# A spectral filter over 16 images: expansions moved ahead of projections, row blocks of 16, and another order of stores and loads

## Chip, cores and metric

One core of one Trainium2 chip. The metric is the device time of one execution in microseconds (us); lower is better.

## The reference, cut to what matters

The input x is 16 images of 256 channels by 128 x 128 in float32, w_in is 16 x 256, w_out 256 x 16.

```python
x_proj = jnp.einsum('mc,bchw->bmhw', w_in, x)               # 16 modes
fs = jnp.fft.fftshift(jnp.fft.fft2(x_proj, norm='ortho'), axes=(-2, -1))
mag_avg = jnp.abs(fs).mean(axis=1)
weighted = (mag_avg * high_mask).reshape(B, -1)
energy = ...                                  # per batch: sums of weighted in 180 bins of angle
...                                           # smooth, find up to two peaks, gain 1.2 / 0.8 / 1.0 per frequency
fs_enh = fs * gain[:, None, :, :]
x_enh = jnp.fft.ifft2(jnp.fft.ifftshift(fs_enh, axes=(-2, -1)), norm='ortho').real
out = jnp.einsum('cm,bmhw->bchw', w_out, x_enh)
return x + out
```

## The kernel before

A batch is one image: 16.8 MB in, 16.8 MB out. It is cut into 16 tiles of 8 rows; a tile holds 2 x 128 channels (k = 0, 1) and is loaded by one DMA of 1 MB into one of 23 slots in SBUF. The sum is written back into the slot, and each of a tile's two halves is stored by a DMA of 0.5 MB. All DMAs are issued by SyncE in one hand-written order (`step`, L331 on): a load waits until both halves of the tile that had its slot are stored, a store until its addition is done. Since 23 is 16 + 7, seven loads of the next batch (0 to 6) need nothing of the old batch's sums; loads 7 to 15 wait for the stores of old tiles 0 to 8.

The work of two batches is interleaved in `stream(old, new)`, which each engine has in its own form, in steps s:

- `project(new, s)` (TensorE, L377): 16 instructions bring the 256 channels of tile s to 16 modes. ScalarE copies the product (L556), `turn_tile` (L388) transposes it, and ScalarE writes it to its place (`write_turned`, L566): to the image, and from tile 8 on to `late_rows`, which VectorE folds into the image (L657, L658). Projection s waits until tile s - 1 is written; a write to `late_rows` waits for the fold ahead of it.
- `filter_rows` (L410) computes rows of the filtered image of the old batch, `copy_rows` (ScalarE, L573) copies them to `y_sb`.
- `expand(old, s)` (L428) brings the 16 modes back to channels for two halves n = 2s and 2s + 1, in three rotating pairs of PSUM banks. It waits until the first addition of the tile expanded before is done. VectorE adds each half to x in its slot (L664).
- `keep_warm` (L394) is products that nobody reads, so that TensorE isn't idle. `WARM_BEFORE` says how many stand ahead of a projection.

Projections 0 and 1 of a batch stand ahead of `stream`. After projection 15 come, in this order, the transforms (L472, L481, L492), the sums of magnitudes and bins, the choice of the gain, its product with the spectrum, the back transform (L526), the first `filter_rows` and then expansion 0 of what is now the old batch.

A block of rows is what one `filter_rows`/`copy_rows` produces: before, 32 rows in 4 blocks, computed in two parts. The matmuls of an expansion each use 32 rows of the array, four of them side by side.

Of the kernel before, what the change touches and what calls it, by code (L numbers as in the profile page):

```python
# [18 lines left out]
P = 128  # L19
# [16 lines left out]
WARM_BEFORE = {10: 8, 11: 12, 12: 14, 13: 16, 14: 18, 15: 18}  # L36
PAIRS = 2 * TILES
BLOCKS = 4
BLOCK_TILES = TILES // BLOCKS
BROWS = H // BLOCKS  # L40
CHUNK = 4
ROWS_AT = {0: (1, 0), 1: (1, 1), 4: (2, 0), 5: (2, 1), 8: (3, 0), 9: (3, 1)}
# [3 lines left out]
FIRST_STORES = 6  # L46
# [66 lines left out]
def row_order():  # L113

    h = np.arange(H // 2).reshape(BLOCKS // 2, 2, BANDS, CHUNK)
    return h.transpose(0, 3, 2, 1).reshape(-1)
# [41 lines left out]
def spectral_filter(nc, x, w_in_t, w_out_t, mats, theta, bin_counts, reach, out):  # L158
# [7 lines left out]
    with ExitStack() as ctx:  # L166
# [39 lines left out]
        y_sb = [room[:, 512 * s:512 * s + 512] for s in range(2)]  # L206
# [32 lines left out]
        yp = ps[:, 7, :].rearrange("p (i n) -> p i n", i=CHUNK)  # L239
# [73 lines left out]
        def _(sp):  # L313
# [17 lines left out]
            def step(b):  # L331
# [4 lines left out]
                for t in range(TILES):  # L336
                    if b.number > 0 and t >= SPARE:
                        due = min(FIRST_STORES + NK * (t - SPARE), NEEDED)
# [25 lines left out]
        def _(pe):  # L364
# [32 lines left out]
            def filter_rows(b, block, part):  # L397

                if part == 0:
                    if block == 0:  # L400
                        pe.wait_ge(v_copied, b.at(GROUPS, GROUPS))
                    else:
                        pe.wait_ge(y_copied, b.at(BLOCKS, block))
                late = block >= BLOCKS // 2
                half_block = BLOCKS - 1 - block if late else block
                for i in range(CHUNK // 2 * part, CHUNK // 2 * part + CHUNK // 2):
# [5 lines left out]
                if part == 1:  # L412
                    mm.then_inc(y_ready, 1)

            def expand(b, s):

                block = ORDER[2 * s][0] // BLOCK_TILES
                pe.wait_ge(y_copied, b.at(BLOCKS, block + 1))
                if s > 0:
                    pe.wait_ge(added, b.at(PAIRS, 2 * s - 1))  # L420
                for n in (2 * s, 2 * s + 1):
                    t, k = ORDER[n]
                    for i in range(2):
                        chunk = 2 * (t % BLOCK_TILES) + i
                        stands = 2 * BANDS - 1 - chunk if block >= BLOCKS // 2 else chunk
                        g, e = stands % BANDS, stands // BANDS
                        rows = slice(BAND * g, BAND * g + BAND)
                        mm = nc.tensor.matmul(expanded[n % 3][:, i, :], w_out_sb[rows, e, P * k:P * k + P],  # L428
                                              y_sb[block % 2][rows, :], start=True, stop=True,
                                              tile_position=(BAND * g, 0), skip_group_check=True)  # L430
# [367 lines left out]
```

## Time and profile before

| | |
|---|---|
| median of 3 runs | 1501.88 us (1498.26 to 1504.47) |
| the profiled execution's own time | 1505.56 us |
| its span, first to last instruction | 1503.8 us |
| TensorE, VectorE, ScalarE busy | 87%, 59%, 25% of the span |
| packets on the SyncE queue | 92.9% of 16 DMA engines' span |
| moved | 540.81 MB, mean 360 GB/s |
| mean granted TensorE clock | 0.984 |

The profile is of one execution. Busy shares are means over the whole span; since the same engine is bound in one part of a batch and idle in another, the single batches have to be looked at.

### The profile page before, as it was taken

The numbers are of one execution on the slowest core, as the hardware profiler recorded it, in microseconds if no ns is written. First come the engines' busy times: TensorE is split into PE (matmuls) and PEld (weight loads), VectorE is DVE, ScalarE is ACT, GpSimd is POOL, SyncE is SP. The second block draws the span as 40 slices with busy tenths as digits, with TensorE's granted clock in tenths as the row PEclk, the third lists the DMA queues.
The fourth block names the chain that finished last, engine by engine and source line by source line (L and its number), as shares of the span: only waits on it lengthen the run. The fifth ranks groups of instructions, "written<-read, shape, count | busy, mean of one in ns | idle before, by whom it ended". The sixth has DMA issues, their size and how long they took to land.

```text
span 1503.8 us, 30506 instructions
## 1 busy us (share of the span) xinstructions
PE 1308.9 (87%) x13320; PEld 827.3 (55%) x13320; DVE 892.5 (59%) x1477; ACT 368.5 (25%) x897; POOL 0.2 (0%) x4
## 2 busy tenths in 40 slices
PE   7888889888888888989988988888989888898865
PEld 3655647455474655646556474654746556474642
DVE  0365665746647565565656647476575656657466
ACT  2322223222232222222221232221222222222200
POOL 0000000000000000000000000000000000000000
PEclk9999999999999999999999999999999999999976
DMA  9869999998999989999999999999999999998938
GB/s 363 333 248 387 354 395 383 340 380 338 388 371 381 384 334 389 368 390 384 342 386 340 386 397 354 387 340 385 362 385 382 339 387 353 395 382 330 390 125 330
DMA packets 144596, 540.81 MB, mean 360 GB/s; under 512 B 12752, under 2 KB 13136, under 8 KB 144336
## 3 DMA queue, kind: packets, MB, share of 16 engines
q1 hardware_dynamic: 144464, 538.86, 92.9%
q8 instruction: 106, 1.74, 0.5%
q14 instruction: 26, 0.21, 0.0%
HBM read 270.38 MB, written 268.44 MB: 358 GB/s over the span
## 4 chain that ended last, share of the span: by engine, by line
PE 43%; DMA 36%; DVE 13%; ACT 4%; issue 2%; SPq 2%; DVEq 0%
DMA out<-x_slots 20%; DMA x_slots<-in_x 16%; PE ps L428 12%; PE ps L377 8%; DVE x_slots L664 7%; PE ps L410 4%; PE ps L526 4%; PE ps L394 3%; PE ps L388 3%; PE ps L472 3%; PE ps L481 2%; PE ps L492 2%; ACT spectrum L624 1%; PE ps L516 1%; ACT image L566 1%
## 5 line engine op out<-in xcount | busy, mean ns | idle before, releaser
L664 DVE TENSOR_TENSOR x_slots<-ps,x_slots 128x1024 f32<-128x1024 f32 x512 | 603.2, 1220 | 317.2 <-PE ps L428 317.2
L377 PE MATMUL ps<-x_slots,w_in_sb 128*32 128x256 f32 x4096 | 275.0, 385 | 101.5 <-DMA x_slots<-in_x 73.8
L428 PE MATMUL ps<-room,w_out_sb 32*128 32x512 f32 x2048 | 299.3, 654 | 31.1 <-DVE x_slots L664 29.0
L394 PE MATMUL ps<-mats_sb 128*128 128x256 bf16 x2168 | 283.7, 274 | 4.3 <-DMA mats_sb<-in_mats 4.3
L394 PEld LDWEIGHTS ps<-mats_sb 128*128 128x128 bf16 x2168 | 206.5, 98 | 50.2 <-issue 19.3
L377 PEld LDWEIGHTS ps<-x_slots,w_in_sb 128*32 128x32 f32 x4096 | 112.7, 109 | 205.1 <-DMA x_slots<-in_x 88.3
L556 ACT COPY projected<-ps 128x256 f32<-128x256 f32 x256 | 95.2, 372 | 510.0 <-PE ps L377 510.0
L428 PEld LDWEIGHTS ps<-room,w_out_sb 32*128 32x128 f32 x2048 | 83.0, 186 | 132.0 <-issue 113.2
L410 PE MATMUL ps<-mats_sb,spectrum 128*128 128x128 f32 x1024 | 139.6, 282 | 14.0 <-ACT spectrum L624 9.6
L410 PEld LDWEIGHTS ps<-mats_sb,spectrum 128*128 128x128 f32 x1024 | 124.7, 193 | 48.0 <-issue 29.5
L388 PEld LDWEIGHTS ps<-mats_sb,projected 128*128 128x128 f32 x512 | 51.6, 141 | 176.8 <-ACT projected L556 164.1
L388 PE MATMUL ps<-mats_sb,projected 128*128 128x128 f32 x512 | 112.6, 302 | 9.8 <-ACT projected L556 9.8
L657 DVE TENSOR_TENSOR image<-image,late_rows 128x128 f32<-128x128 f32 x128 | 36.3, 284 | 79.8 <-ACT late_rows L566 79.8
L682 DVE TENSOR_TENSOR image<-image 128x260 f32<-128x260 f32 x64 | 27.2, 425 | 93.7 <-ACT image L598 93.7
L566 ACT COPY late_rows<-ps 128x128 f32<-128x128 f32 x128 | 50.3, 393 | 121.9 <-PE ps L388 121.9
L566 ACT COPY image<-ps 128x128 f32<-128x128 f32 x128 | 49.0, 383 | 121.1 <-PE ps L388 121.1
L573 ACT COPY room<-ps 128x512 f32<-128x512 f32 x64 | 37.5, 586 | 150.9 <-PE ps L410 150.9
L526 PE MATMUL ps<-mats_sb,spectrum 128*128 128x128 f32 x512 | 63.8, 285 | 10.3 <-DVE spectrum L763 10.0
L526 PEld LDWEIGHTS ps<-mats_sb,spectrum 128*128 128x128 f32 x512 | 61.2, 199 | 13.6 <-issue 6.7
L472 PE MATMUL ps<-mats_sb,image 128*64 128x130 f32 x1024 | 60.3, 276 | 9.3 <-DVE image L658 9.3
L472 PEld LDWEIGHTS ps<-mats_sb,image 128*64 128x64 f32 x1024 | 56.4, 137 | 13.7 <-DVE image L658 13.7
L481 PE MATMUL ps<-image,mats_sb 128*128 128x260 f32 x256 | 61.1, 389 | 0.0
(55 smaller groups left out, 661.9 us busy)
## 6 DMA issues: line engine op xcount, KB each, us to landing
x_slots<-in_x SPq DMA_DIRECT2D x256, 1024.0 KB, 12.6
out<-x_slots SPq DMA_DIRECT2D x512, 512.0 KB, 10.0
bin_counts_sb<-in_bin_counts SPq DMA_DIRECT2D x1, 1139.2 KB, 18.7
mats_sb<-in_mats SPq DMA_DIRECT2D x1, 482.0 KB, 3.5
w_out_sb<-in_w_out_t SPq DMA_DIRECT2D x8, 16.0 KB, 11.8
theta_sb<-in_theta SPq DMA_DIRECT2D x1, 65.0 KB, 10.9
reach_sb<-in_reach SPq DMA_DIRECT2D x1, 65.0 KB, 11.4
w_in_sb<-in_w_in_t SPq DMA_DIRECT2D x1, 16.0 KB, 3.2
```

The source lines that it names most:

```text
L377: mm = nc.tensor.matmul(pj[BAND * j:BAND * j + BAND, :], w_in_sb[:, k, :], xs[:, b.slot(t), k, 2 * W * rows:2 * W * rows + 2 * W], start=( ...
L388: mm = nc.tensor.transpose(tr[:, to, :], pc[:, W * r:W * r + W], matrix["ident"])
L394: nc.tensor.matmul(ps[:, bank, 0:C], idle[:, 0:P], idle, start=True, stop=True, skip_group_check=True)
L410: mm = nc.tensor.matmul(yp[:, i, :], turned_rows[:, sine, half_block, rows, :], table, start=(sine == 0), stop=(sine == 1), skip_group_che ...
L428: mm = nc.tensor.matmul(expanded[n % 3][:, i, :], w_out_sb[rows, e, P * k:P * k + P], y_sb[block % 2][rows, :], start=True, stop=True, til ...
L472: mm = nc.tensor.matmul(half[g][64 * d:64 * d + 64, m // 2, place], xt[:, MG * g + m, 64 * d:64 * d + 64], table, start=True, stop=True, t ...
L481: mm = nc.tensor.matmul(spec[g][:, c], matrix["fold"], half_done[:, MG * g:MG * g + MG, c, :], start=True, stop=True, skip_group_check=True)
L526: mm = nc.tensor.matmul(back_h[g][:, m, :], spectrum[:, MG * g + m, 1:1 + P], matrix["back_h"], start=True, stop=True, skip_group_check=True)
L556: nc.scalar.copy(pc[:], pj).then_inc(pc_copied, 1)
L566: nc.scalar.copy(rows, src).then_inc(xt_written, 1)
L573: nc.scalar.copy(y_sb[block % 2].rearrange("p (i n) -> p i n", i=CHUNK), yp).then_inc(y_copied, 1)
L664: nc.vector.tensor_tensor(rows, expanded[n % 3], rows, ALU.add).then_inc(added, 1)
```

## The change

Six things change together. In steps 9, 10 and 11 two tiles are expanded instead of one, in step 12 the last, and none in steps 13 to 15 (`EXPANDS`). An expansion is cut in two halves of columns, with 4 products of 256 columns each instead of 4 of 512 in all; with a transpose of the new batch in the step, it stands between the two halves of the step's first expansion. Blocks have 16 rows instead of 32: 8 blocks, `filter_rows` in one part, four places in `y_sb`. Blocks 1 to 7 are filtered behind expansions 0, 2, 4, ... 12. The products that keep TensorE busy go from 8 to 18 ahead of projections 10 to 15 to 16 ahead of projection 8 and 4 ahead of 12 to 15; they stand behind the wait for the turned tile now. SyncE issues eight half stores ahead of load 7 instead of six, and then three ahead of each load instead of two, until the 19 stores that the loads need are out.

```diff
--- before.py
+++ after.py
@@ -33,17 +33,20 @@
 PARTS = 3
 
 AHEAD = 2
-WARM_BEFORE = {10: 8, 11: 12, 12: 14, 13: 16, 14: 18, 15: 18}
+WARM_BEFORE = {8: 16, 12: 4, 13: 4, 14: 4, 15: 4}
+
+EXPANDS = [(s,) for s in range(9)] + [(9, 10), (11, 12), (13, 14), (15,), (), (), (), ()]
 PAIRS = 2 * TILES
-BLOCKS = 4
+BLOCKS = 8
 BLOCK_TILES = TILES // BLOCKS
 BROWS = H // BLOCKS
-CHUNK = 4
-ROWS_AT = {0: (1, 0), 1: (1, 1), 4: (2, 0), 5: (2, 1), 8: (3, 0), 9: (3, 1)}
+CHUNK = 2
+ROWS_AT = {BLOCK_TILES * (block - 1): block for block in range(1, BLOCKS)}
 
 ORDER = [(t + i, k) for t in range(0, TILES, 2) for k in range(NK) for i in range(2)]
 ADDED = {pair: n + 1 for n, pair in enumerate(ORDER)}
-FIRST_STORES = 6
+FIRST_STORES = 8
+STORES_PER_LOAD = 3
 NEEDED = max(ADDED[t, k] for t in range(TILES - SPARE) for k in range(NK))
 
 HIGH_RATIO, ALPHA, BETA = 0.3, 1.2, 0.8
@@ -112,8 +115,8 @@
 
 def row_order():
 
-    h = np.arange(H // 2).reshape(BLOCKS // 2, 2, BANDS, CHUNK)
-    return h.transpose(0, 3, 2, 1).reshape(-1)
+    h = np.arange(H // 2).reshape(BLOCKS // 2, BANDS, 2, CHUNK)
+    return h.transpose(0, 3, 1, 2).reshape(-1)
 
 
 def transform_tables():
@@ -203,7 +206,7 @@
 
         GW = MG * HW_
         room = sb("room", [P, 2 * 512])
-        y_sb = [room[:, 512 * s:512 * s + 512] for s in range(2)]
+        y_sb = [room[:, 256 * s:256 * s + 256] for s in range(4)]
         parts = sb("magnitude_parts", [P, PARTS * HW_ + BAND - PARTS], BF16)
         small = sb("small", [P, 4])
         top = sb("top", [P, 8])
@@ -236,7 +239,7 @@
         expanded = [ps[:, 2 * n:2 * n + 2, :] for n in range(3)]
         pj = ps[:, 6, 0:2 * W]
         tr = ps[:, 6, 2 * W:4 * W].rearrange("p (r n) -> p r n", r=2)
-        yp = ps[:, 7, :].rearrange("p (i n) -> p i n", i=CHUNK)
+        yp = ps[:, 7, 0:CHUNK * W].rearrange("p (i n) -> p i n", i=CHUNK)
 
 
 
@@ -335,7 +338,7 @@
                 issued = 0
                 for t in range(TILES):
                     if b.number > 0 and t >= SPARE:
-                        due = min(FIRST_STORES + NK * (t - SPARE), NEEDED)
+                        due = min(FIRST_STORES + STORES_PER_LOAD * (t - SPARE), NEEDED)
                         for n in range(issued, due):
                             store(b.before(), n)
                         issued = due
@@ -394,62 +397,67 @@
                     nc.tensor.matmul(ps[:, bank, 0:C], idle[:, 0:P], idle, start=True, stop=True,
                                      skip_group_check=True)
 
-            def filter_rows(b, block, part):
-
-                if part == 0:
-                    if block == 0:
-                        pe.wait_ge(v_copied, b.at(GROUPS, GROUPS))
-                    else:
-                        pe.wait_ge(y_copied, b.at(BLOCKS, block))
+            def filter_rows(b, block):
+
+                if block == 0:
+                    pe.wait_ge(v_copied, b.at(GROUPS, GROUPS))
+                else:
+                    pe.wait_ge(y_copied, b.at(BLOCKS, block))
                 late = block >= BLOCKS // 2
                 half_block = BLOCKS - 1 - block if late else block
-                for i in range(CHUNK // 2 * part, CHUNK // 2 * part + CHUNK // 2):
+                for i in range(CHUNK):
                     rows = CHUNK - 1 - i if late else i
                     for sine in range(2):
                         table = matrix["back_w" if not sine else "late_sine_back_w" if late else "sine_back_w"]
                         mm = nc.tensor.matmul(yp[:, i, :], turned_rows[:, sine, half_block, rows, :], table,
                                               start=(sine == 0), stop=(sine == 1), skip_group_check=True)
-                if part == 1:
-                    mm.then_inc(y_ready, 1)
-
-            def expand(b, s):
-
-                block = ORDER[2 * s][0] // BLOCK_TILES
-                pe.wait_ge(y_copied, b.at(BLOCKS, block + 1))
-                if s > 0:
-                    pe.wait_ge(added, b.at(PAIRS, 2 * s - 1))
+                mm.then_inc(y_ready, 1)
+
+            def expand(b, s, half):
+
+                block = s // BLOCK_TILES
+                if half == 0:
+                    pe.wait_ge(y_copied, b.at(BLOCKS, block + 1))
+                    if s > 0:
+                        pe.wait_ge(added, b.at(PAIRS, 2 * s - 1))
                 for n in (2 * s, 2 * s + 1):
                     t, k = ORDER[n]
-                    for i in range(2):
-                        chunk = 2 * (t % BLOCK_TILES) + i
+                    for bank in range(2):
+                        chunk = BANDS * (t % BLOCK_TILES) + 2 * bank + half
                         stands = 2 * BANDS - 1 - chunk if block >= BLOCKS // 2 else chunk
-                        g, e = stands % BANDS, stands // BANDS
+                        g, e = divmod(stands, 2)
                         rows = slice(BAND * g, BAND * g + BAND)
-                        mm = nc.tensor.matmul(expanded[n % 3][:, i, :], w_out_sb[rows, e, P * k:P * k + P],
-                                              y_sb[block % 2][rows, :], start=True, stop=True,
-                                              tile_position=(BAND * g, 0), skip_group_check=True)
-                    mm.then_inc(ex_ready, 1)
+                        columns = slice(CHUNK * W * half, CHUNK * W * half + CHUNK * W)
+                        mm = nc.tensor.matmul(expanded[n % 3][:, bank, columns],
+                                              w_out_sb[rows, e, P * k:P * k + P], y_sb[block % 4][rows, :],
+                                              start=True, stop=True, tile_position=(BAND * g, 0),
+                                              skip_group_check=True)
+                    if half == 1:
+                        mm.then_inc(ex_ready, 1)
 
             def stream(old, new):
 
                 if old:
                     keep_warm(10, 5)
-                    filter_rows(old, 0, 0)
-                    filter_rows(old, 0, 1)
+                    filter_rows(old, 0)
                     keep_warm(5, 5)
                 ahead = AHEAD if old else 0
                 for s in range(TILES + 1 if new else TILES):
-                    if old and s < TILES:
-                        expand(old, s)
+                    pairs = EXPANDS[s] if old else ()
+                    if pairs:
+                        expand(old, pairs[0], 0)
                     if old and new and ahead <= s - 1:
                         turn_tile(new, s - 1)
-                    if old and s in ROWS_AT:
-                        filter_rows(old, *ROWS_AT[s])
+                    for e in pairs:
+                        if e != pairs[0]:
+                            expand(old, e, 0)
+                        expand(old, e, 1)
+                        if e in ROWS_AT:
+                            filter_rows(old, ROWS_AT[e])
                     if new and ahead <= s < TILES:
                         if old and s in WARM_BEFORE:
-                            if old:
-                                pe.wait_ge(y_copied, old.at(BLOCKS, BLOCKS))
-                            keep_warm(WARM_BEFORE[s])
+                            pe.wait_ge(xt_written, new.at(TILES, s))
+                            keep_warm(WARM_BEFORE[s], 6)
                         project(new, s)
                         if not old:
                             keep_warm(2)
@@ -567,10 +575,10 @@
 
             def copy_rows(b, block):
                 act.wait_ge(y_ready, b.at(BLOCKS, block + 1))
-                if block >= 2:
-
-                    act.wait_ge(ex_ready, b.at(PAIRS, 2 * BLOCK_TILES * (block - 1)))
-                nc.scalar.copy(y_sb[block % 2].rearrange("p (i n) -> p i n", i=CHUNK), yp).then_inc(y_copied, 1)
+                if block >= 4:
+
+                    act.wait_ge(ex_ready, b.at(PAIRS, NK * BLOCK_TILES * (block - 3)))
+                nc.scalar.copy(y_sb[block % 4].rearrange("p (i n) -> p i n", i=CHUNK), yp).then_inc(y_copied, 1)
 
             def stream(old, new):
                 if old:
@@ -579,8 +587,9 @@
                 for s in range(TILES + 1 if new else TILES):
                     if old and new and ahead <= s - 1:
                         write_turned(new, s - 1)
-                    if old and s in ROWS_AT and ROWS_AT[s][1] == 1:
-                        copy_rows(old, ROWS_AT[s][0])
+                    for e in EXPANDS[s] if old else ():
+                        if e in ROWS_AT:
+                            copy_rows(old, ROWS_AT[e])
                     if new and ahead <= s < TILES:
                         copy_projected(new, s)
                         if not old:
@@ -664,11 +673,15 @@
                     nc.vector.tensor_tensor(rows, expanded[n % 3], rows, ALU.add).then_inc(added, 1)
 
                 for s in range(TILES + 1 if new else TILES):
-                    if old and s < TILES:
-                        add(2 * s)
-                        add(2 * s + 1)
+                    pairs = EXPANDS[s] if old else ()
+                    for e in pairs[0:1]:
+                        add(2 * e)
+                        add(2 * e + 1)
                     if new and TILES // 2 <= s - 1:
                         fold(s - 1)
+                    for e in pairs[1:]:
+                        add(2 * e)
+                        add(2 * e + 1)
 
             def copy_spectrum(g):
```

## Rows read from the trace of the kernel before

**Rows 1.** The head of the profile page.

```profile
span 1503.8 us, 30506 instructions
```

**Rows 2.** Windows: length, busy us of each engine (instructions), clock, DMA share, GB/s.

```profile
639.00:650.00 11.00, 9.88 (x108) 5.24 (x110) 8.32 (x8) 3.24 (x8) 0.00 (x0) 1.00 1.00 332
650.00:679.00 29.00, 24.75 (x256) 13.19 (x250) 19.37 (x25) 5.93 (x15) 0.00 (x0) 1.00 1.03 415
679.00:684.00 5.00, 5.00 (x57) 2.86 (x52) 2.76 (x4) 0.85 (x3) 0.00 (x0) 1.00 0.84 209
...
719.50:723.30 3.80, 3.35 (x29) 2.10 (x31) 1.60 (x2) 0.58 (x1) 0.00 (x0) 1.00 0.10 40
...
86.30:1359.50 1273.20, 1129.05 (x11662) 718.77 (x11662) 779.56 (x1289) 321.42 (x784) 0.00 (x0) 1.00 0.96 370
...
1453.40:1503.80 50.40, 31.17 (x160) 13.01 (x160) 36.41 (x31) 1.76 (x3) 0.00 (x0) 0.69 0.83 333
```

**Rows 3.** Timeline of SyncE's queue: start us, us, line; first stores of two batches.

```profile
632.42 6.54 SPq L329 DMA_DIRECT2D out<-x_slots  x6
...
722.96 0.36 SPq L329 DMA_DIRECT2D out<-x_slots  x1
```

**Rows 4.** One load of line L323, the first behind the batch's first stores.

```profile
L323 SPq DMA_DIRECT2D x_slots<-in_x x1: 452/452/452, 639.0 to 639.0; - x1
...
DMA to landing us min/median/max: 8.5/8.5/8.5
```

**Rows 5.** Chain of waits ahead of the last projections: start us, us, what.

```profile
669.66 8.66 DMA x_slots<-in_x
...
685.29 1.97 PE ps L394 x18
```

**Rows 6.** Chain of waits around the first expansions of the next batch.

```profile
717.80 2.07 PE ps L410 x16
...
719.89 0.59 ACT room L573
...
720.53 1.15 PE ps L428 x8
...
723.07 1.14 PE ps L428 x8
...
730.08 0.14 issue
```

**Rows 7.** Timeline of step 8, all engines, up to the next expansion.

```profile
653.49 0.31 PEld L428 LDWEIGHTS ps<-room,w_out_sb 32*128 32x128 f32 x8 [0.41 <-issue]
653.49 1.14 PE L428 MATMUL ps<-room,w_out_sb 32*128 32x512 f32 x8
...
654.57 0.44 PE L388 MATMUL ps<-mats_sb,projected 128*128 128x128 f32 x2
654.67 2.36 DVE L664 TENSOR_TENSOR x_slots<-ps,x_slots 128x1024 f32<-128x1024 f32 x2 [0.72 <-PE ps L428]
...
654.84 1.05 PE L410 MATMUL ps<-mats_sb,spectrum 128*128 128x128 f32 x8
...
655.83 1.07 PE L377 MATMUL ps<-x_slots,w_in_sb 128*32 128x256 f32 x16
656.83 0.31 PEld L428 LDWEIGHTS ps<-room,w_out_sb 32*128 32x128 f32 x8 [0.41 <-issue]
```

**Rows 8.** Timeline behind projection 15, all engines.

```profile
687.19 1.07 PE L377 MATMUL ps<-x_slots,w_in_sb 128*32 128x256 f32 x16
687.22 0.28 DVE L657 TENSOR_TENSOR image<-image,late_rows 128x128 f32<-128x128 f32 x1
687.42 0.29 DVE L658 TENSOR_TENSOR image<-image,late_rows 128x128 f32<-128x128 f32 x1
...
688.75 0.44 PE L388 MATMUL ps<-mats_sb,projected 128*128 128x128 f32 x2 [0.49 <-ACT projected L556]
...
689.23 0.39 ACT L566 COPY late_rows<-ps 128x128 f32<-128x128 f32 x1 [0.53 <-PE ps L388]
```

## The prediction, made before the changed kernel ran

> **What bounds the kernel now.** I read the head of the page, then the windows of one batch, SyncE's rows, one landing, the chain of waits, and single steps in the timeline. Take the batch whose first half store is issued at 632.42; the next one's is at 722.96 [rows 3], so a batch takes 90.54 us, and 14 of them take 1273.2, 90.94 each [rows 2]. The windows show the 16 DMA engines nearly always busy, but not at one rate: 415 GB/s at best, 332 in 639 to 650, 209 in 679 to 684, 40 in the 3.8 us before the first store [rows 2]. At 415 a half store (0.524 MB) takes 1.26 us, and the 64 half-store units of a batch would take 81. The first slow stretch follows the first load behind the first stores (8.5 us to landing [rows 4]), the second is where SyncE issues the last load only after store 18 has landed, with one load queued ahead. The third is the wait for the new batch's first sum.
>
> The chain of waits shows the loop: it goes through a load (8.66) to projection 13, then TensorE alone through projections 14 and 15, eighteen warm-ups ahead of each [rows 5], the transforms, the first filtered rows, expansion and addition [rows 6], and back through expansions to the queue. From first store to projection 15 are 687.19 - 632.42 = 54.77 us [rows 3, 8]; from there to the next first store 722.96 - 687.19 = 35.77. The queue rules the first part up to load 15, computation the second. The question is what the change makes of each. Times "at" below count from the first store; expansion 0 starts 2.43 ahead of it (720.53 and 722.96 [rows 3, 6]).
>
> **Part 1, blocks of 16 rows: -1.1 us a batch.** From the first filter to the first expansion it is 720.53 - 717.80 = 2.73 now [rows 6]. The filter's instructions go from 16 to 8; eight span 1.05 with 0.28 for the last, so they start 0.11 apart [rows 7]: -0.89. The copy goes from 0.59 [rows 6] to 0.38, an estimate from L566's 0.39 for half of it [rows 8]: -0.21. Left are 1.63; the five warm-ups behind the filter end sooner, at 0.89 + 0.55 + 0.10. The later filters have the same eight instructions as a part had before, seven instead of six of them. The one behind expansion 0 still fits in the wait for an addition; the one in step 2 doesn't. Second part: 35.77 - 1.10 = 34.67.
>
> **Part 2, the split expansions.** A burst of 8 occupies 653.49 to 654.57 = 1.07 [rows 7]. Its four row groups run together, so it is two rounds of 512 columns; by the filter's rate (128 columns in 0.11) a round is 0.43 to 0.44, which leaves 0.21 for filling and emptying the array, paid once a burst. The eight loads of weights are over after 0.31, while the first round still streams, so later rounds get theirs for nothing. Two halves back to back are four rounds of 256 and again 1.07. With the turn between them the 0.21 is paid twice: 0.64 each. The turn takes 654.57 to 654.84 = 0.28 [rows 7], with its own emptying (0.1, what 655.83 - 654.84 = 0.99 has above eight filter products of 0.11) 0.37. So expansion and turn take 1.65 where they took 1.35. The Trainium skill (TensorEngine Tiling (Array Packing), Key Properties) says that changing the tiling mode drains the engine; the trace agrees, by that 0.1. Bounds of the extra: 0 to 0.3 a tile.
>
> The wait inside a step: expansion s+1 waits for the first addition of tile s. Without a turn that is 723.07 - 720.53 = 2.54 from expansion to expansion [rows 6]. The addition needs both halves; the turn between them and the second filling push it by 1.65 - 1.07 = 0.58: 3.12. It then starts 1.18 + 0.58 = 1.76 behind its expansion's start (653.49 to 654.67 [rows 7]). Steps now: 0 and 1: 2.54 each. Step 2 (filter, projection, no turn): 1.07 + 0.89 + 0.15 for switching and refilling + 1.00 (655.83 to 656.83 [rows 7]) = 3.11. Steps 3, 5, 7: 3.12. Steps 4 and 6, TensorE's own work with a filter: 1.65 + 0.89 + 0.15 + 1.00 = 3.69. Step 8 the same with 16 warm-ups at 1.97/18 = 0.109 each [rows 5]: 3.69 + 1.75 = 5.44. Expansion 9 starts 30.37 after expansion 0, at 27.9; before it was at 656.83 - 632.42 = 24.4 [rows 3, 7]. So it is 3.5 us later. Half of it is the warm-ups, which stand ahead of projection 8 on TensorE: they begin at 25.1, just when load 8 lands by part 4, and what hides them if it is late is only that wait.
>
> **Part 3, two tiles a step.** Steps 9 and 10: 3.12 to the second expansion, then 1.07 + 0.89 + 0.15 + 1.00 = 3.11: 6.23 each. Step 11 has no filter; there VectorE ends last: two pairs of additions (2.36 a pair [rows 7]) with a fold (0.28 and 0.20 more [rows 8]) between and the 0.14 of issue [rows 6] give 5.8. Expansion 15 starts at 30.37 + 18.26 = 48.63. Its projection 12 waits for the turn's copy and four warm-ups (0.44 and 0.10 of switching): 0.64 + 0.48 + 0.40 + 0.14 + 0.54 = 2.2 later. Steps 13 to 15 have no expansion to lie under the copies: projection to turn 688.75 - 687.19 = 1.56, to the copy 0.48, the copy 0.40, issue 0.14 [rows 6, 8], warm-ups 0.54: 3.12 each; in step 13 the copy into late_rows also waits 0.3 for fold 11, behind additions 30 and 31. Together 11.8. Projection 15 starts at 48.63 + 11.8 - 2.43 = **58.0**, against 54.77. Additions 19 to 31 are all done by then, so SyncE issues the remaining 13 stores without a wait.
>
> **Part 4, the queue.** Eight stores ahead, then three per load. Expansion 3 starts at 5.8 and store 7's addition ends at 5.8 + 1.76 + 2.36 = 9.9, so load 7 is issued at 10.3 instead of 6.6, again into a nearly empty queue: 8.5 to landing [rows 4] gives 18.8. In units of a half store load 7 is the 10th, load 8 the 15th, 9 the 20th, 10 the 25th, 11 the 29th, 15 the 37th. By 1.26 a unit they land at 25.1, 31.4, 37.8, 42.8 and 52.9 (store 18, the last that a load needs, is issued at 30.9, and the queue gets to it at 39). Store 18 (27th) lands with loads 11 to 14 still queued, so the stretch of 209 GB/s goes: some 2.5 us given back. But the projections come at 21.0 (7), 26.9 (8), 33.2 (9), 39.4 (10), 44.6 (11), 58.0 (15), each behind its load. The queue stops being the bound in that part, and its gain goes into the idle stretch before the first store, which grows from 3.8 to about 6.
>
> **The sum.** A batch: 58.0 + 34.67 = 92.6. Fourteen make 1296.4, against 1273.2: +23.2. First batch -1.1, the last turn-over +2.1, the final stream (additions 2.54 a tile either way) 0. The profiled execution's 1505.56 (span 1503.8 [rows 1]) becomes 1529.8; it lies 3.7 above the median of the runs, so I forecast **1526 us**, 1.6% slower.
>
> **Rivals.**
> *The queue leads, faster.* If TensorE's steps up to 11 are at least 3.6 us shorter than summed (no price for the split, the warm-ups in a wait for load 8) and load 7 lands nearer the old 15.1 than 18.8 (say 17), load 11 lands at 41.0, projection 15 13.4 later (58.0 - 44.6) at 54.4, a batch takes 89.1: 15 x -1.9 = **1473**. For it: the lost 209 GB/s stretch is real and part 1 is certain. Against it: the steps are the trace's own rows. 0.2.
> *It cancels.* The split costs nothing but the rest holds: 0.3 less in thirteen tiles would take 2 to 3 us off, but load 11 at 42.8 then binds: 56.2 + 34.7 = 90.9, **1501**. 0.17.
> *Weights loaded in the open.* With four rounds a tile, rounds 3 and 4 may wait for their weights, 0.11 each: 0.2 in 14 tiles, 95.5 a batch, **1570**. For it: rows have only two rounds. Against: the 0.31 above. The Trainium skill (TensorE: Matmul & The Clock Gate, Part 3, The mechanism) says loads overlap running products only in another row group; the trace shows them overlapping in the same four. 0.05.
> *The clock falls.* TensorE now rests about 1 us in each of steps 12 to 15; the final stream, busy 31.17 of 50.4, has a granted clock of 0.69 [rows 2]. A fall in half the batches, 2 us each, gives **1541**. 0.08.
> The forecast itself (1511 to 1538): 0.5.
>
> **Numbers.** Under 0.5% (7.5 us) a measurement of this kernel can't tell from no change. Faster 0.20 (the first rival), same 0.17 (the second), slower 0.63 (the others). The likeliest's own range is 1511 to 1538; with the rivals of both signs, 1476 to 1545.
>
> **What would show it.** Right: expansion to expansion 3.1 in steps 3, 5, 7 and 3.7 in 4 and 6; projection 8 behind 16 warm-ups without a wait for its load; projections 12 to 15 3.1 apart with no DMA wait; projection 15 at 58; an idle queue of 6 us before each first store. Wrong: projections 9 to 15 released by loads, first stores 89 to 90 us apart, or expansions with turns no dearer than 1.35.

## The result and the profile after

The changed kernel takes 1538.98 us (median of 8 runs, 1533.8 to 1541.18), beside 1500.94 for the kernel before (8 runs). The ratio is 1.0246 with a 95% interval of 1.0225 to 1.0267: slower, as forecast, but by half as much again: 2.5% for 1.6%. It is 1 us above the range that the forecast gave for itself (1511 to 1538) and inside the wider one (1476 to 1545). The profiled execution took 1538.48, its span is 1536.7 against 1503.8 [rows 1].

The summary of the chain of waits, first of the page before, then of the page after, shows what kind of change it was:

```profile
PE 43%; DMA 36%; DVE 13%; ACT 4%; issue 2%; SPq 2%; DVEq 0%
```

```profile
PE 65%; DVE 24%; ACT 5%; issue 3%; SPq 2%; DMA 1%; DVEq 0%; ACTq 0%
```

Transfers have left the chain; TensorE and VectorE, waiting for each other, fill it. The costliest groups say it again (busy us, mean ns | idle before, releaser), before and after:

```profile
L377 PE MATMUL ps<-x_slots,w_in_sb 128*32 128x256 f32 x4096 | 275.0, 385 | 101.5 <-DMA x_slots<-in_x 73.8
L428 PE MATMUL ps<-room,w_out_sb 32*128 32x512 f32 x2048 | 299.3, 654 | 31.1 <-DVE x_slots L664 29.0
```

```profile
L431 PE MATMUL ps<-room,w_out_sb 32*128 32x256 f32 x4096 | 342.7, 422 | 127.5 <-DVE x_slots L673 127.5
L380 PE MATMUL ps<-x_slots,w_in_sb 128*32 128x256 f32 x4096 | 275.1, 386 | 5.2 <-DMA x_slots<-in_x 5.2
```

Projections (L377, now L380) waited 74 us for loads, now 5; expansions (L428, now L431) waited 29 us for additions, now 127.5, and are busy 43 us longer.

One batch again, the seventh. Its first store, that of the next batch, and the landings of loads 7 and 15 (to compare with [rows 3] and [rows 4]):

```profile
645.92 0.36 SPq L332 DMA_DIRECT2D out<-x_slots  x1
...
738.83 0.36 SPq L332 DMA_DIRECT2D out<-x_slots  x1
...
L326 SPq DMA_DIRECT2D x_slots<-in_x x1: 469/469/469, 656.3 to 656.3; - x1
...
DMA to landing us min/median/max: 7.9/7.9/7.9
...
L326 SPq DMA_DIRECT2D x_slots<-in_x x1: 368/368/368, 687.0 to 687.0; - x1
...
DMA to landing us min/median/max: 12.7/12.7/12.7
```

So 92.91 us lie between first stores, where it was 90.54. Load 7 lands at 656.3 + 7.9 - 645.9, 18.2 by the unrounded times, and load 15 at 687.0 + 12.7 - 645.9 = 53.8.

The chain of waits in steps 3 and 4, and around step 9 (to compare with [rows 6]):

```profile
651.81 0.64 PE ps L431 x8
652.46 0.37 PE ps L391 x2
652.83 0.66 PE ps L431 x8
653.48 0.02 issue
653.50 1.24 DVE x_slots L673
654.74 0.14 issue
654.88 0.71 PE ps L431 x8
...
671.45 1.75 PE ps L397 x16
673.21 1.00 PE ps L380 x16
...
682.20 1.24 DVE x_slots L673
```

Each line is one link. A product in float32 stands as two instructions in these rows, so the x8 of half an expansion are its four products. Expansion 3 is 0.64, turn 0.37, second half 0.66, then an addition (1.24) for which expansion 4 waits; projection 3, 1.00 long, lies beside it, so TensorE is idle for some 0.5 of that. Ahead of projection 8 stand the sixteen products, 1.75, on the chain.

The end of the first part in the timeline (to compare with [rows 8]):

```profile
694.73 1.07 PE L380 MATMUL ps<-x_slots,w_in_sb 128*32 128x256 f32 x16
...
697.13 0.39 ACT L574 COPY late_rows<-ps 128x128 f32<-128x128 f32 x1 [0.89 <-DVE image L667]
...
698.12 1.07 PE L380 MATMUL ps<-x_slots,w_in_sb 128*32 128x256 f32 x16
...
701.14 1.07 PE L380 MATMUL ps<-x_slots,w_in_sb 128*32 128x256 f32 x16
...
704.16 1.07 PE L380 MATMUL ps<-x_slots,w_in_sb 128*32 128x256 f32 x16
```

Projections 12 to 15, none of which waits for a load: 3.39, 3.02, 3.02 apart. The copy into `late_rows` between the first two is released by VectorE's fold. Projection 15 is at 704.16 - 645.92 = 58.2, and the first store of the next batch 34.67 later.

Windows after (to compare with [rows 2]):

```profile
656.30:664.00 7.70, 7.29 (x89) 4.07 (x82) 5.20 (x5) 1.95 (x6) 0.00 (x0) 1.00 0.99 293
664.00:687.00 23.00, 19.79 (x234) 11.99 (x236) 16.41 (x18) 4.64 (x13) 0.00 (x0) 1.00 1.03 409
687.00:699.70 12.70, 8.95 (x111) 4.27 (x107) 8.49 (x13) 2.52 (x7) 0.00 (x0) 1.00 1.02 413
...
734.40:739.10 4.70, 4.03 (x41) 3.25 (x45) 1.82 (x3) 1.05 (x3) 0.00 (x0) 1.00 0.00 0
...
84.20:1394.10 1309.90, 1108.06 (x12698) 729.04 (x12698) 780.02 (x1289) 329.27 (x841) 0.00 (x0) 0.99 0.91 360
...
1491.00:1536.70 45.70, 26.14 (x288) 19.13 (x288) 36.42 (x31) 2.42 (x7) 0.00 (x0) 0.87 0.92 368
```

The queue runs at 409 to 413 GB/s through to load 15; the stretch of 209 GB/s is gone. But load 15 lands at 53.8, hardly sooner than before (over the fourteen full batches it is 54.1 on average, against 54.8): the slower start (eight stores paced by additions, then 293 GB/s behind the first load) used up what the end gave back. And 4.7 us at no traffic stand ahead of the next first store.

Fourteen batches take 1309.9 us, 93.56 each, and not 14 x 92.91 = 1300.7. Six of them are 93.9 to 94.5. In each of the six the granted clock fell once to half (from 2.4 to 1.2 GHz) for 3.4 us: twice some 3 us after the first store, and at 31.5, 37.8, 37.9 and 44.2. Here is the one at 37.9, behind a stretch in which TensorE waited for additions (length, busy us of each engine, clock, DMA share, GB/s):

```profile
306.30:309.50 3.20, 1.79 (x22) 0.92 (x26) 1.93 (x3) 0.72 (x2) 0.00 (x0) 1.00 1.01 402
309.50:312.90 3.40, 3.40 (x24) 2.74 (x20) 2.85 (x5) 0.00 (x0) 0.00 (x0) 0.50 1.03 422
```

In batches without a fall expansions 2, 10, 12 and 14 start at 2.66, 31.35, 37.65 and 43.94, each behind a wait of some 1.4 us for an addition, and every fall begins within 0.6 us of one of these starts. But the same waits stand in all fourteen batches, and eight had no fall; what picks the batch is not shown.

Of the 32.9 us between the spans, 36.7 are in these fourteen batches, 3.1 in the last turn-over, -2.1 before the first store and -4.7 in the final stream (where the granted clock is 0.87 instead of 0.69 [rows 2]).

### The profile page after: what moved, and what is told of

Its sections match the earlier page's. It is cut to its first block, busy times and chain, and to the rows that moved or that the text cites. A ratio compares the mean times of both kernels' runs of the same rounds, so it can differ in the third digit from the quotient of the medians.

```text
span 1536.7 us, 33078 instructions
## 1 busy us (share of the span) xinstructions
PE 1279.9 (83%) x14558; PEld 844.1 (55%) x14558; DVE 893.0 (58%) x1477; ACT 377.6 (25%) x961; POOL 0.2 (0%) x4
## 4 chain that ended last, share of the span: by engine, by line
PE 65%; DVE 24%; ACT 5%; issue 3%; SPq 2%; DMA 1%; DVEq 0%; ACTq 0%
PE ps L431 20%; DVE x_slots L673 15%; PE ps L380 9%; PE ps L412 8%; PE ps L391 5%; PE ps L397 5%; PE ps L534 4%; PE ps L480 4%; PE ps L489 4%; PE ps L500 4%; ACT spectrum L633 2%; ACT late_rows L574 2%; PE ps L524 2%; SPq L326 2%; PE ps L512 1%
## 5 line engine op out<-in xcount | busy, mean ns | idle before, releaser
L431 PE MATMUL ps<-room,w_out_sb 32*128 32x256 f32 x4096 | 342.7, 422 | 127.5 <-DVE x_slots L673 127.5
L431 PEld LDWEIGHTS ps<-room,w_out_sb 32*128 32x128 f32 x4096 | 180.6, 186 | 250.0 <-issue 246.1
L380 PE MATMUL ps<-x_slots,w_in_sb 128*32 128x256 f32 x4096 | 275.1, 386 | 5.2 <-DMA x_slots<-in_x 5.2
L397 PE MATMUL ps<-mats_sb 128*128 128x256 bf16 x1358 | 192.4, 275 | 31.4 <-ACT late_rows L574 27.1
L397 PEld LDWEIGHTS ps<-mats_sb 128*128 128x128 bf16 x1358 | 123.0, 98 | 80.9 <-ACT late_rows L574 42.6
L412 PE MATMUL ps<-mats_sb,spectrum 128*128 128x128 f32 x1024 | 153.9, 295 | 13.9 <-ACT spectrum L633 13.1
L380 PEld LDWEIGHTS ps<-x_slots,w_in_sb 128*32 128x32 f32 x4096 | 107.8, 109 | 104.9 <-issue 43.7
L412 PEld LDWEIGHTS ps<-mats_sb,spectrum 128*128 128x128 f32 x1024 | 129.3, 198 | 57.8 <-issue 39.4
L581 ACT COPY room<-ps 128x256 f32<-128x256 f32 x128 | 47.7, 372 | 345.1 <-PE ps L412 345.1
L534 PE MATMUL ps<-mats_sb,spectrum 128*128 128x128 f32 x512 | 63.7, 284 | 21.7 <-DVE spectrum L776 21.7
L534 PEld LDWEIGHTS ps<-mats_sb,spectrum 128*128 128x128 f32 x512 | 60.7, 198 | 26.1 <-DVE spectrum L776 19.4
```

Source lines behind the costliest of these rows:

```text
L380: mm = nc.tensor.matmul(pj[BAND * j:BAND * j + BAND, :], w_in_sb[:, k, :], xs[:, b.slot(t), k, 2 * W * rows:2 * W * rows + 2 * W], start=( ...
L397: nc.tensor.matmul(ps[:, bank, 0:C], idle[:, 0:P], idle, start=True, stop=True, skip_group_check=True)
L412: mm = nc.tensor.matmul(yp[:, i, :], turned_rows[:, sine, half_block, rows, :], table, start=(sine == 0), stop=(sine == 1), skip_group_che ...
L431: mm = nc.tensor.matmul(expanded[n % 3][:, bank, columns], w_out_sb[rows, e, P * k:P * k + P], y_sb[block % 4][rows, :], start=True, stop= ...
L534: mm = nc.tensor.matmul(back_h[g][:, m, :], spectrum[:, MG * g + m, 1:1 + P], matrix["back_h"], start=True, stop=True, skip_group_check=True)
```

## The experiments

Eleven kernels, each profiled, and timed beside the kernel before; every ratio below is to that. Times within a batch count from its first store, and the fourteen full batches are those between the first stores of batches 1 and 15.

**1. Without the products ahead of projection 8.**

```diff
-WARM_BEFORE = {8: 16, 12: 4, 13: 4, 14: 4, 15: 4}
+WARM_BEFORE = {12: 4, 13: 4, 14: 4, 15: 4}
```

> The changed kernel without the 16 products ahead of projection 8. Theory (TensorE's chain of expansions, filters and projections sets the first part of a batch): expansion 9 comes up to 1.75 us sooner, but load 8 landed 26.2 us after the first store and projection 8 would then be ready at 25.6, so 0.6 of it becomes a wait for the load; about 1.1 us a batch less, 91.8 between first stores, 1522 us. Rival (the queue sets it): nothing, 1539. Rival (the products keep the clock up): more falls of the clock and no gain, 1539 or more.

1516.09 us, ratio 1.0106 (1.0064 to 1.0148): 23 less than the changed kernel. Batches without a fall of the clock are 91.4 to 93.2; in the one I read, projection 8 is at 25.5, when load 8 lands, and projection 15 at 56.8. Without a fall a batch takes 92.0 on average, 0.9 less than with the products, and 1.5 less at best. The clock falls in four full batches instead of six, at 42 to 43. The theory holds (the gain is 23 us where it had 17), the two rivals don't.

**2. Expansions in one piece, the turn behind them.**

```diff
                     if pairs:
                         expand(old, pairs[0], 0)
+                        expand(old, pairs[0], 1)
                     if old and new and ahead <= s - 1:
                         turn_tile(new, s - 1)
                     for e in pairs:
                         if e != pairs[0]:
                             expand(old, e, 0)
-                        expand(old, e, 1)
+                            expand(old, e, 1)
```

> The changed kernel with both halves of every expansion back to back and the turn behind them. Theory (two halves around a turn pay filling and emptying twice and hold back the addition): steps 3, 5, 7 go from 3.14 to 3.07, steps 4 and 6 from 3.74 to 3.33 or 3.4, the steps with two tiles from 6.3 to 5.65; up to 2.7 us a batch, of which loads 9 to 11 (ready 1.1 to 1.4 ahead of their projections now) let about 1.5 through: 91.4 a batch, 1515 us. Rival (the split is free): 1539.

1501.47 us, ratio 0.9998 (0.9972 to 1.0025): 37 us less than the changed kernel, as much as the whole change had lost. The matmuls are the same in number and size; only their order has changed. Two bursts of its timeline, one step apart:

```profile
555.72 1.15 PE L431 MATMUL ps<-room,w_out_sb 32*128 32x256 f32 x16
...
556.80 0.44 PE L391 MATMUL ps<-mats_sb,projected 128*128 128x128 f32 x2
...
558.79 1.15 PE L431 MATMUL ps<-room,w_out_sb 32*128 32x256 f32 x16
```

Sixteen instructions of 256 columns take 1.08 from their start to the turn, what eight of 512 took (1.07 [rows 7]), and a step 3.07. In its page the group of expansions is busy 298.9 us, not 342.7:

```profile
L431 PE MATMUL ps<-room,w_out_sb 32*128 32x256 f32 x4096 | 298.9, 406 | 86.7 <-DVE x_slots L674 85.6
```

Projection 15 is at 55.7 instead of 58.2 in one batch without a fall (55.3 to 56.6 over the eight such), 2.5 sooner where I had expected 1.5: the stores leave sooner too, and loads 9 to 11, which I had held fixed, land 0.5 to 0.7 sooner.

Two things of this run change the reading. Projection 11 now starts within 0.1 us of load 11's landing in all fourteen batches, so without the split the loads of the new order lead again. And the clock still falls in six of them, each time some 3 us after the first store, behind the wait ahead of expansion 2; they take 92.0 on average, the other eight 90.6.

**3. The old order of stores in the changed kernel.**

```diff
-FIRST_STORES = 8
-STORES_PER_LOAD = 3
+FIRST_STORES = 6
+STORES_PER_LOAD = 2
```

> The changed kernel with six stores first and then two per load, as before. Theory (the queue no longer sets anything in the first part): loads 7 to 12 land 3 to 7 us sooner relative to the first store, nobody waits for them, the stretch of some 210 GB/s ahead of load 15 comes back, and the time stays within 0.5% of 1539. Rival (the new order is a gain that hides inside a loss): load 15 comes after projection 15 is due and it gets slower, 1550 or more.

1538.21 us, ratio 1.0254 (1.0214 to 1.0294): the same as the changed kernel. Load 11 lands at 36.0 on average instead of 43.9 and nobody takes advantage. Seven batches are 92.9, seven 94.5. So in the changed kernel TensorE and VectorE set the period by themselves.

**4. Products in the waits for additions.**

```diff
+            REST = {2: 8, 10: 8, 12: 8, 14: 8, 15: 4}
+            def rest(b, s):
+                pe.wait_ge(added, b.at(PAIRS, 2 * s - 2))
+                keep_warm(REST[s], 2 * (2 * s % 3))
...
+                        if pairs[0] in REST:
+                            rest(old, pairs[0])
                         expand(old, pairs[0], 0)
...
+                            rest(old, e)
                             expand(old, e, 0)
```

> The changed kernel with eight products that nobody reads in TensorE's waits for an addition ahead of expansions 2, 10, 12 and 14, and four ahead of 15. Theory (the batches of 94.5 instead of 92.9 are the ones in which the granted clock fell, and it fell because TensorE waited there): no falls in the 14 full batches, all of them 92.9, about 9 us less in sum, 1530. Rival (the falls have nothing to do with these waits): as many 94.5 as now, 1539; if the products delay the expansions, more.

1528.81 us, ratio 1.0189 (1.015 to 1.0229). All fourteen full batches are 92.9, and the clock stays whole in them:

```profile
86.30:1387.00 1300.70, 1160.79 (x13202) 765.55 (x13202) 779.20 (x1289) 329.25 (x841) 0.00 (x0) 1.00 0.92 363
```

36 more products a batch made the kernel 10 us faster. The falls, 9 us in sum, came from these waits.

**5. Blocks of 16 rows alone, in the kernel before.** From the changed kernel, with:

```diff
-EXPANDS = [(s,) for s in range(9)] + [(9, 10), (11, 12), (13, 14), (15,), (), (), (), ()]
+EXPANDS = [(s,) for s in range(16)] + [()]
-ROWS_AT = {BLOCK_TILES * (block - 1): block for block in range(1, BLOCKS)}
+ROWS_AT = {0: 1, 1: 2, 4: 3, 5: 4, 8: 5, 9: 6, 10: 7}
-WARM_BEFORE = {8: 16, 12: 4, 13: 4, 14: 4, 15: 4}
+WARM_BEFORE = {11: 12, 12: 14, 13: 16, 14: 18, 15: 18}
-FIRST_STORES = 8
-STORES_PER_LOAD = 3
+FIRST_STORES = 6
+STORES_PER_LOAD = 2
```

and the edit of experiment 2. The warm-ups stand behind the wait for the last block's `y_copied` again and use the old buffer, as in the kernel before.

> The kernel before with blocks of 16 rows alone (one tile a step, expansion in one piece ahead of the turn, old order of stores and loads, old warm-ups except that filter block 7 takes the place of the eight ahead of projection 10). Theory (the part from projection 15 to the next first store is computation alone and gets 1.1 us shorter): 89.4 a batch, 1485 us. Rival (the queue sets the period, the shorter part only fills its idle stretch): 1501.

1486.33 us, ratio 0.9904 (0.9869 to 0.994). Fourteen batches take 1256.7, 89.8 each against 90.9, and from projection 15 to the next first store it is 34.67, as in the changed kernel. Projection 15 starts at 55.1 on average in both. This part of the change is a gain of 15 us, and all of it is the shorter way to the first store.

**6. The new order of stores alone, in the kernel before.**

```diff
-FIRST_STORES = 6
+FIRST_STORES = 8
-                        due = min(FIRST_STORES + NK * (t - SPARE), NEEDED)
+                        due = min(FIRST_STORES + 3 * (t - SPARE), NEEDED)
```

> The kernel before with eight stores first and then three per load, nothing else. Theory (three stores per load delay loads 7 to 12 more than the full queue ahead of load 15 gives back): load 11 lands at 43 to 44 after the first store instead of 36.0, and from projection 11 on TensorE needs 17 us with the old warm-ups: projection 15 at 60 instead of 54.8, 96 a batch, 1585 us. Rival (what the order is for: no starved queue ahead of load 15): load 15 1 to 2.5 us sooner, 1465 to 1490.

1572.74 us, ratio 1.0468 (1.0439 to 1.0496), 95.6 a batch. Load 11 of one batch, whose first store is at 565.5:

```profile
L323 SPq DMA_DIRECT2D x_slots<-in_x x1: 1312/1312/1312, 593.5 to 593.5; - x1
DMA to landing us min/median/max: 14.0/14.0/14.0
```

It lands at 42.0 where it was 36. Over the fourteen full batches load 15 lands at 52.8 on average, 2.0 sooner than in the kernel before, and projection 15 starts at 59.8 instead of 55.1, since the expansions and up to 18 warm-ups a step still stand behind load 11: it is 17.0 from projection 11 to 15. The clock also falls in thirteen of the fourteen; the batch without a fall takes 94.8, so most of the 4.6 a batch is the order itself. The order is a loss by itself. In the changed kernel projections 11 and 15 are 13.2 apart, and 14.0 in the quickest batch of the next run, which has four warm-ups and one tile a step: so most of what makes the order bearable there is that the warm-ups are fewer, and not that tiles are expanded ahead of the late loads.

**7. One tile a step in the changed kernel.**

```diff
-EXPANDS = [(s,) for s in range(9)] + [(9, 10), (11, 12), (13, 14), (15,), (), (), (), ()]
+EXPANDS = [(s,) for s in range(16)] + [()]
```

> The changed kernel with one tile expanded in every step. Theory (in the new order of stores loads 9 to 15 land at 32.4, 38.5, 43.6 ... 53.8 after the first store, so two tiles a step cost little): projection 11 at 43.6, projection 15 at 57.4 instead of 58.2, about 92.1 a batch, 1527 us. Rival (the steps with two tiles, bound by the additions, are the loss): projection 15 with load 15 at 54, 89 a batch, 1480.

1542.67 us, ratio 1.0278 (1.0221 to 1.0334): a miss, 16 us over what I expected, but the rival's 1480 is further off. The loads land where expected (43.4 for load 11, 53.9 for 15), and the batches are 92.4 to 96.1: the clock falls in every full batch, beginning 31 to 46 after the first store (once at 3) and for up to 10 us. TensorE now waits for loads there with nothing to do, 86.7 us in all beside the 5.2 of the changed kernel:

```profile
L380 PE MATMUL ps<-x_slots,w_in_sb 128*32 128x256 f32 x4096 | 288.2, 401 | 88.9 <-DMA x_slots<-in_x 86.7
```

Two tiles a step were not the loss: the quickest batches here are 92.4 to 92.6, at most 0.5 under the changed kernel's 92.9. That the new waits bring the falls is likely, but not tried here.

**8 and 9. Blocks of 16 rows, store 18 two loads sooner, fewer warm-ups.** From experiment 5:

```diff
-                        due = min(FIRST_STORES + STORES_PER_LOAD * (t - SPARE), NEEDED)
+                        due = (6, 8, 10, 12, 14, 17, 19, 19, 19)[t - SPARE]
-WARM_BEFORE = {11: 12, 12: 14, 13: 16, 14: 18, 15: 18}
+WARM_BEFORE = {11: 12, 12: 12, 13: 12, 14: 4, 15: 4}
```

> Blocks of 16 rows as in the run with blocks alone; six stores first, two per load, but three ahead of load 12 and two ahead of load 13, so that store 18 lands with loads 13 and 14 still queued; warm-ups 12, 12, 12, 4, 4 ahead of projections 11 to 15. Theory (the starved queue ahead of load 15 and the 18 warm-ups each hold the last projections back by 1 to 1.5): load 13 at 47.2, load 15 at 52.3, projection 15 at 53.4, 88.1 a batch, 1465 us. Rival (the starved stretch comes with any switch from mixed traffic to loads alone): load 15 at 53.8 as ever, 88.5 to 89.4 a batch from the blocks and the warm-ups alone, 1475 to 1485.

1472.82 us, ratio 0.9816 (0.9793 to 0.9839): the fastest of all, 1.8% faster than the kernel before, with 89.06 a batch on average. The gain is there, the forecast landing isn't: load 15 was to land at 52.3. Of the two reasons that I gave the runs don't say which carries more. On average it lands at 54.0, where it was 54.5 in experiment 5 and 54.8 in the kernel before, and projection 15 starts at 54.4 instead of 55.1; in all three it starts within 0.3 to 0.6 of the landing. The new order and the fewer warm-ups came together, and I didn't part them. The second has the same order and 12, 14, 16, 12, 4 products:

> As the run best1, with 12, 14, 16, 12 and 4 warm-ups ahead of projections 11 to 15 instead of 12, 12, 12, 4, 4. In best1 the granted clock fell in 12 of 14 batches, 42 to 44 us after the first store, in the wait for load 12. Theory (a fall there costs part of the following two steps): no falls, projection 15 at 53.5 to 54 with load 15, 88.0 to 88.3 a batch, 1460 to 1465 us. Rival (the falls lie in waits for loads and cost nothing): 88.7 a batch as in best1, 1472.

1477.77 us, ratio 0.9827 (0.9797 to 0.9857), not to be told from the first, with 89.4 a batch. Six full batches have a fall of the clock instead of the first's eleven (my expectation said twelve), at no gain; those six take 89.5 on average, the other eight 89.4. A fall while TensorE waits for load 12 costs nothing that these runs can tell. The rival was right.

**10. Loads sooner still.** From experiment 9:

```diff
-                        due = (6, 8, 10, 12, 14, 17, 19, 19, 19)[t - SPARE]
+                        due = (4, 6, 9, 11, 14, 16, 19, 19, 19)[t - SPARE]
```

> As best2, with the first loads sooner: four stores ahead of load 7, then 6, 9, 11, 14, 16 and 19 in all ahead of loads 8 to 13. Theory (the slow stretch 8 to 16 us after the first store comes from load 7 entering a queue that holds only stores paced by the additions; with loads in it sooner the queue is full sooner): loads 7 to 15 land 1 to 2 us sooner, projection 15 at 52.5 to 53, 87.2 a batch, 1450 us. Rival (the slow stretch follows the first load wherever it stands): 0.5% or less from best2.

1543.79 us, ratio 1.0269 (1.0238 to 1.03): over 6% above what I expected, and not in the rival's way either. SyncE's queue in one batch shows why:

```profile
564.90 2.10 SPq L332 DMA_DIRECT2D out<-x_slots  x3
576.29 0.39 SPq L326 DMA_DIRECT2D x_slots<-in_x  x1
```

Load 9 needs store 6 (counted from 0), the first of the three in the first row, which I had put behind load 8 in the queue. SyncE stood still for over 9 us at load 9 until that store landed, with two stores behind it in flight. Load 7 lands sooner, as meant, but load 9 at 28.2 on average instead of 25.9, and load 15 at 58.0 instead of 54.1. In this queue a load should not stand close behind the store it waits for.

**11. The changed kernel with three parts taken back:** experiments 1, 2 and 3 in one.

> The changed kernel with three of its parts taken back: no products ahead of projection 8, expansions in one piece ahead of the turn, old order of stores. What is left are the blocks of 16 rows, two tiles a step in steps 9 to 11, and four warm-ups ahead of projections 12 to 15. Theory (two tiles a step neither cost nor gain when the loads set the pace: projections wait for loads 9 to 15 again): projection 15 with load 15 at 54 to 54.5, 89 a batch, 1480 to 1490 us, some more if the clock falls in the waits for loads. Rival (the steps with two tiles are a loss of their own): above 1500.

1483.56 us (1468.66 to 1490.68), ratio 0.9837 (0.9781 to 0.9893). Eight full batches are 88.9 to 89.7; six are 91.2 to 92.5, in which the clock falls 54.5 to 56 after the first store, when the last load has landed and the way to the next first store begins, for up to 7 us. One of the eight has a fall at 3.2 and takes 89.6 all the same. The wide spread of the runs goes with the clock: the slowest had a mean granted clock of 0.979, the fastest 0.994. With loads in the lead again, two tiles a step with four warm-ups and one tile a step with the old warm-ups (experiment 5, ratio 0.9904) can't be told apart.

## Why the prediction was right

Direction, mechanism and most terms held; the size was 1.6% where 2.5% came, 1 us outside the forecast's own range. The term that was mis-sized is the clock, put at nothing in the sum.

- **The queue gives way to computation in the first part.** Right: 74 us of waits for loads became 5, and experiment 3 moved load 11 by 8 us for nothing.
- **Part 1, -1.1 a batch.** Right: 34.67 forecast, 34.67 measured in the profile, and experiment 5 has it without the split, the pairing and the new order.
- **Part 2, the split.** Right in the profile: 0.64, 0.37, 0.66 for 0.64, 0.37, 0.64; expansion 4 starts 3.14 after 3 (3.12), expansion 9 at 28.2 (27.9). Experiment 2 shows that it is the largest loss, 37 us: without it the change is worth nothing either way. That the rest comes to zero is a balance: blocks of 16 rows gain 15 us (experiment 5), and the new order together with the products ahead of projection 8 costs some 24, since taking these back as well gives 0.9837 (experiment 11) for 0.9998. The split works in two ways, by 43 us more of TensorE's time and by holding the addition back for which the next expansion waits. The price of 0.3 a tile was at the upper end of its bounds and fits.
- **The warm-ups ahead of projection 8.** 1.75 on the chain, as said; taken out, 1.5 of it comes back at best and 0.9 on average, since load 8 lands just then and the later loads come within reach.
- **Part 3.** Expansion 9 to 11 took 6.30 (6.23), 13 to 15 5.80 (5.8), projection 15 at 58.2 (58.0). That two tiles a step aren't a loss of their own is shown by experiments 7 and 11.
- **Part 4.** Load 7 at 18.2 (18.8), load 11 at 43.6 (42.8), load 15 at 53.8 (52.9); a gap without traffic of 4.7 ahead of the store (about 6).
- **The period: 92.91 for 92.6.** So the forecast's own sum is short by 0.3 a batch, 4 us. Most of it is the filter burst behind an expansion, 1.09 for 0.89 + 0.15, which puts expansion 9 at 28.2; and 58.0 + 34.67 is 92.67, not 92.6.
- **What was mis-sized: the clock.** It stood among the rivals, at 0.08, as a thing that might happen instead of the forecast; it came on top of it. Six of fourteen batches, 1.6 each (one 1.0), 9 us in sum. I had put it in steps 12 to 15, where it never fell in the full batches. It fell behind the waits ahead of expansions 2, 10, 12 and 14, which my own sum had: 1.4 us of idleness each. Experiment 4 shows it. That rival's 1541 is nearer to the measured time than my 1526, but by luck: it had about the right size, in the wrong place.
- **The rest.** The last turn-over came out 3.1 instead of 2.1 longer; there too the clock falls once more, 31.6 after the first store, and in experiment 4, without that fall, it is 2.0 longer. The final stream is 4.7 shorter, which I had at nothing, and the first store 2.1 sooner instead of 1.1. What sets the final stream's length was not tried; the clock is at half for 31.0 us of it before and for 12.1 after. Together: 14 x 0.3 for the period, 9.2 for the clock, 1.0 for the turn-over, -1.0 for the first store and -4.7 for the final stream are 8.7, and the profiled execution is 1538.48 where 1529.8 was summed. It is luck that the final stream's 4.7 took back what the period was short. The medians are 38 apart and the profiled executions 33: I took 3.7 off for the profiled execution of before standing above its median, and the one of after stands 0.5 below its own. So of the 13 us between 1526 and 1538.98, 8.7 are terms of the sum and 4.2 this step.

The rivals: no cancelling (the split is dear), no weights loaded in the open (sixteen instructions of 256 columns in one piece take 1.08, as eight of 512 do). The Trainium skill (TensorE: Matmul & The Clock Gate, Part 3, The mechanism) says that "LDWEIGHTS overlaps with in-flight MATMULs only when row_grp differs"; by that sentence alone experiment 2 would have had about 1.3 a burst, an estimate of 1.07 and two more rounds of weights at 0.11. The trace does not agree with it: it has 1.08. The faster rival fell with its condition, load 7 at about 17 and TensorE's steps 3.6 shorter; they came as summed.

## What to carry to other kernels

Work put between two halves of a burst is not free even when the total number of columns stays: here it cost 0.3 us a tile and 37 us in all, and whoever waits for the burst's end waits for the inserted work too. Before filling an engine's gap, ask which releaser the gap was hiding and where the filler delays the next one.

An order of transfers is judged by when each load is needed, not by the mean rate: here the new order kept the queue full to the end, and the last load landed less than 1 us sooner while the middle ones came 7 to 8 us late. A part that gains (blocks of 16 rows) should be timed by itself before it is joined to one that loses.

## What the runs showed of the hardware

- A burst of row-tiled products had a fixed part of about 0.22 us, an estimate: the two halves of an expansion take 0.64 and 0.66 apart and 1.08 together. More rounds of weights cost nothing: 16 instructions of 256 columns or 8 of 512 both take 1.07 to 1.08.
- The granted clock fell to half (1.2 GHz) for 3.4 us where TensorE had been busy 1.79 of the 3.20 us before; 36 more products a batch in its waits removed every fall in fourteen batches. Such a fall cost 1.6 us (94.5 for 92.9). In the wait for load 12 it cost nothing measurable (experiments 8 and 9), and behind the last load, on the way to the next first store, about 2 to 3 us (experiment 11).
- The queue's rate differed from stretch to stretch: 209 GB/s in the kernel before where one load was queued ahead of the last (679 to 684 [rows 2]) and 293 in the changed kernel behind the first load of a batch, after eight stores, but 413 in its last stretch before load 15 (687.00 to 699.70). No run varies the depth of the queue by itself, so the cause of the difference is not shown.
